# Softmax division by 32x32 block transpositions on VectorE, and one job a score step, in two relative attention layers

### Which function is being tuned?

```python
qkv = (x @ w_qkv + b_qkv)                       # q, k, v: (B * 12, 1024, 16)
attn = einsum('bqd,bkd->bqk', q * scale, k)
rel_h = einsum('bhwc,hkc->bhwk', r_q, Rh)       # per query: 32 row terms
rel_w = einsum('bhwc,wkc->bhwk', r_q, Rw)       # and 32 column terms
attn = attn + rel_h[..., :, None] + rel_w[..., None, :]
attn = softmax(attn, axis=-1)
out = einsum('bqk,bkd->bqd', attn, v)
return out @ w_proj + b_proj
```

### What was edited?

The division by the softmax sums used four transpositions on TensorE of the output (`sel`), a reciprocal, a widening copy on GpSimd, four transpositions back of the inverses (`inv`) and a product. It becomes two 32x32 block transpositions on VectorE with a reciprocal and a product between them. ScalarE's copy of `O` is gone with it. The projection of V is made in two halves. Each step has one job (step 13 also has an empty slot), and the relative rows move from steps 6, 7, 9 and 11 to steps 8 to 11.

```diff
-    JOBS = {0: ("qk0",), 1: ("sel1",), 2: ("qk1",), 3: ("inv1", "v"), 4: ("nm10",), 5: ("nm11",), 6: ("wo10", "rel0"),
-            7: ("rel1",), 8: ("wo11",), 9: ("rel2",), 10: ("sel0",), 11: ("rel3", "inv0"), 12: ("nm00",), 13: ("wo00", "nm01"),
-            14: ("wo01",), 15: ("pad",)}
+    JOBS = {0: ("qk0",), 1: ("qk1",), 2: ("v0",), 3: ("v1",), 4: ("nm10",), 5: ("nm11",), 6: ("wo10",), 7: ("wo11",),
+            8: ("rel0",), 9: ("rel1",), 10: ("rel2",), 11: ("rel3",), 12: ("nm00",), 13: ("pad", "nm01"), 14: ("wo00",),
+            15: ("wo01",)}
...
         # GpSimd, unit()
-                if before is not None:
-                    widen(upto(u, "sel1", "dve"), MOVES * (u + 2) if more else MOVES * UNITS)
                 if more:
                     for half in range(2):
                         separate(u + 2, half, upto(u, f"qk{half}", "dve"))
-                    permute(u + 2, 0, upto(u, "rel0", "dve"), 2 * u)
                 if before is not None:
                     for m in range(2):
                         store(before, 1, m, upto(u, f"wo1{m}", "act"))
                 pool.dma_start(wo_sb[:], w["wo"][hg]).then_inc(wo_loaded, 16)
                 if more:
-                    permute(u + 2, 1, upto(u, "rel1", "dve"), 2 * u)
-                widen(upto(u, "sel0", "dve"), MOVES * (u + 2) + MOVES // 2 if more else MOVES * UNITS)
-                if more:
-                    for r in range(2, 4):
-                        permute(u + 2, r, upto(u, f"rel{r}", "dve"), 2 * u + 1)
+                    for r in range(4):
+                        permute(u + 2, r, upto(u, f"rel{r}", "dve"))
...
         # TensorE
-            def tail(u, half, which, to, ready):
-                if which == "sel":
-                    pe.wait_ge(o_out, 2 * u + half + 1)
-                    alone(pe)
-                    for c in range(4):
-                        last = nc.tensor.transpose(T[:, to, P * c:P * c + P], OSB[:, P * c:P * c + P], ident_sb[:])
-                elif which == "inv":
-                    pe.wait_ge(widened, 2 * u + half + 1)
-                    alone(pe)
-                    for c in range(4):
-                        last = nc.tensor.transpose(T[:, to, P * c:P * c + P], inverse_wide[:, P * c:P * c + P], ident_sb[:])
...
+            def tail(u, half, m, to):
+                if m == 0:
+                    pe.wait_ge(normed, 4 * (2 * u + half) + 4)
+                    pe.wait_ge(wo_loaded, 16 * (u + 1))
+                alone(pe)
+                nc.tensor.matmul(T[0:HALF, to], wo_sb[:, m * HALF:(m + 1) * HALF], OSB[:], start=True, stop=True
+                                 ).then_inc(t_ready, 1)
...
         # VectorE
+            def turn(half):
+
+                eng.wait_ge(pv_done, CHUNKS * (half + 1))
+                need(eng, normed, 4 * half)
+                alone(eng)
+                nc.vector.transpose(turned[:], O[:]).then_inc(normed, 1)
+
+            def invert(half):
+                eng.wait_ge(normed, 4 * half + 1)
+                nc.vector.reciprocal(inverse[:], turned[:, DIM:BANK:Q]).then_inc(normed, 1)
+
+            def divide(half):
+                eng.wait_ge(normed, 4 * half + 2)
+                here = turned[:].rearrange("p (t x) -> p t x", x=Q)
+                nc.vector.tensor_tensor(here, here, inverse[:].unsqueeze(2).to_broadcast([P, 4 * G, Q]), ALU.mult
+                                        ).then_inc(normed, 1)
+
+            def turn_back(half):
+                eng.wait_ge(normed, 4 * half + 3)
+                u, odd = divmod(half, 2)
+                if half:
+                    eng.wait_ge(t_ready, upto(u, "wo11" if not odd else "wo01", "pe"))
+                alone(eng)
+                nc.vector.transpose(OSB[:], turned[:]).then_inc(normed, 1)
...
             def body(u, par):
                 for s in range(STEPS):
                     w_, _, m = maxed(u, par, s)
                     if not (is_last(u) and s >= STEPS - AHEAD):
-                        for pr in range(2):
-                            row_max(w_, m, pr)
+                        row_max(w_, m, 0)
+                    half = 2 * u - 1 + s // CHUNKS
+                    if half >= 0:
+                        if s % CHUNKS == 0:
+                            turn(half)
+                            invert(half)
+                        elif s % CHUNKS == 1:
+                            divide(half)
+                        elif s % CHUNKS == 2:
+                            turn_back(half)
+                    if not (is_last(u) and s >= STEPS - AHEAD):
+                        row_max(w_, m, 1)
...
         # ScalarE
-            def outputs(u, half):
...
-                nc.scalar.copy(OSB[:], O[:]).then_inc(o_out, 1)
```

More of the change, by code:

```diff
@@ L914, in attend_rel @@
     AT = {n: i for i, n in enumerate(ORDER)}
-    BY_DVE = ("sel0", "sel1", "inv0", "inv1", "qk0", "qk1", "v", "nm00", "nm01", "nm10", "nm11")
+    BY_DVE = ("qk0", "qk1", "v0", "v1", "nm00", "nm01", "nm10", "nm11")
     BY_BOTH = ("rel0", "rel1", "rel2", "rel3")
-    TAIL1 = {"sel1", "inv1", "wo10", "wo11"}
-    MADE = {"qk0", "qk1", "v", "rel0", "rel1", "rel2", "rel3"}
+    TAIL1 = {"wo10", "wo11"}
+    MADE = {"qk0", "qk1", "v0", "v1", "rel0", "rel1", "rel2", "rel3"}
     SKIP = {0: TAIL1, UNITS - 2: MADE, UNITS - 1: MADE | {"nm00", "nm01"}, UNITS: set(ORDER) - TAIL1}
-    START = [(n, v) for v in range(2) for n in ("qk0", "qk1", "v", "rel0", "rel1", "rel2", "rel3")] + [("nm00", 0)]
-    START += [("nm01", 0), ("pad", 0), ("pad", 0)]
+    START = [(n, v) for v in range(2) for n in ("qk0", "qk1", "v0", "v1", "rel0", "rel1", "rel2", "rel3")]
+    START += [("nm00", 0), ("nm01", 0)]
     assert len(START) % RING == 0
@@ L990, in attend_rel @@
         inverse = sb("inverse", [P, 4 * G])
-        inverse_wide = sb("inverse_wide", [P, BANK])
+        turned = sb("turned", [P, BANK])
         ident_sb = sb("ident", [P, P])
@@ L1018, in attend_rel @@
         pv_done = sem("pv_done")
-        o_out = sem("o_out")
+        normed = sem("normed")
         permuted = sem("permuted")
@@ L1022, in attend_rel @@
         v_placed = sem("v_placed")
-        widened = sem("widened")
         wo_loaded = sem("wo_loaded")
@@ L1115, in section @@
                 if bring:
-                    sp.wait_ge(t_dve, upto(u, "v", "dve"))
+                    sp.wait_ge(t_dve, upto(u, "v1", "dve"))
                     alone(sp)
@@ L1138, in opening @@
                 lines(0, begun("qk1", 0, "dve"))
-                sp.wait_ge(t_dve, begun("v", 0, "dve"))
+                sp.wait_ge(t_dve, begun("v1", 0, "dve"))
                 alone(sp)
@@ L1150, in opening @@
                 lines(1, begun("qk1", 1, "dve"))
-                sp.wait_ge(t_dve, begun("v", 1, "dve"))
+                sp.wait_ge(t_dve, begun("v1", 1, "dve"))
                 alone(sp)
@@ L1196, in separate, with permute @@
                                         ).then_inc(split, 1)
-            def permute(v, r, ready, wide=0):
+            def permute(v, r, ready):
                 pool.wait_ge(t_dve, ready)
@@ L1203, in permute @@
                     pool.wait_ge(split, SPLITS * (v + 1))
-                need(pool, widened, wide)
                 alone(pool)
@@ L1215, in permute @@
                         nc.gpsimd.tensor_copy(dst, src).then_inc(permuted, 1)
[L1217 to L1222, removed]
             def store(b, half, m, ready):
@@ L1232, in place @@
                 need(pool, permuted, MOVES * (v + 1) if not isinstance(v, int) or v else 0)
-                pool.wait_ge(t_dve, begun("v", v, "dve") if isinstance(v, int) and v < 2 else upto(v - 2, "v", "dve"))
+                pool.wait_ge(t_dve, begun("v1", v, "dve") if isinstance(v, int) and v < 2 else upto(v - 2, "v1", "dve"))
                 need(pool, pv_done, STEPS * (v - 1))
@@ L1280, in _ @@
                         unit(hg, b, b % 2, b - 1, False, b < IMAGES - 1)
-            widen(upto(UNITS, "sel1", "dve"), MOVES * UNITS)
             for m in range(2):
@@ L1365, in values @@
                 if kc == 0:
-                    need(pe, o_out, 2 * u + qh)
+                    need(pe, normed, 4 * (2 * u + qh) - 3)
                     pe.wait_ge(v_placed, u + 1)
@@ L1380, in project, with project_v @@
                 last.then_inc(t_ready, 1)
-            def project_v(to):
+            def project_v(half, to):
                 alone(pe)
-                for kc in range(CHUNKS):
+                for c in range(CHUNKS // 2):
+                    kc = CHUNKS // 2 * half + c
                     for k in range(2):
-                        last = nc.tensor.matmul(T[:, to, 64 * kc:64 * kc + 64], X[:, k, P * kc:P * kc + P],
+                        last = nc.tensor.matmul(T[:, to, 64 * c:64 * c + 64], X[:, k, P * kc:P * kc + P],
                                                 wv_sb[:, k], start=k == 0, stop=k == 1)
@@ L1439, in job @@
                     project(u + 2, int(n[2]), to)
-                elif n == "v":
```

(36 more changed lines are left out.)

### What did one profiled run look like?

How to read it: one execution, slowest core, us unless ns; L and a number is a source line. 1 busy time by engine, 2 the same in 40 slices (tenths; PEclk the granted TensorE clock), 3 DMA queues, 4 the chain that set the end, 5 groups by cost and what they waited for, 6 DMA issues and landing times. The chain is left out here.

```text
span 8043.7 us, 157230 instructions
## 1 busy us (share of the span) xinstructions
PE 7011.3 (87%) x56704; PEld 4290.7 (53%) x56704; DVE 4978.2 (62%) x7151; ACT 3803.5 (47%) x7049; POOL 2019.4 (25%) x2407
## 2 busy tenths in 40 slices
PE   3999999999877899469999999997776799999999
PEld 2555555555555556345555555553332466666665
DVE  4555555555555666445555555554888577777776
ACT  0444444444522555224444444443111577777777
POOL 3344344334220000043443443441111000000000
PEclk7999999999988989779999999998766899999999
DMA  7776776776459756477667667664222555455453
GB/s 160 154 140 122 139 136 117 138 140 122 88 178 216 133 110 122 103 163 141 124 129 142 126 124 140 133 123 96 77 72 72 138 124 136 121 130 130 120 135 88
DMA packets 500587, 1025.92 MB, mean 128 GB/s; under 512 B 80391, under 2 KB 276680, under 8 KB 460568
## 3 DMA queue, kind: packets, MB, share of 16 engines
q1 hardware_dynamic: 452694, 932.07, 53.5%
q0 software_dynamic: 47360, 86.53, 6.6%
HBM read 670.94 MB, written 358.93 MB: 128 GB/s over the span
## 5 line engine op out<-in xcount | busy, mean ns | idle before, releaser
L1512 DVE TENSOR_REDUCE a_nmp<-a_S 128x2 f32<-128x1024 f32 x1536 | 1878.8, 1224 | 1153.3 <-PE a_S L1357 1139.9
L1616 ACT ACTIVATE a_PROB<-a_T 128x512 f32<-128x512 f32 x3072 | 1667.7, 595 | 1750.0 <-PE a_T L1336 1742.5
L1215 POOL CAST a_RF<-a_RL 32x512 fp32r<-32x512 f32 x1536 | 1297.7, 845 | 1138.5 <-DVE a_RL L1540 1046.6
L2397 DVE CUSTOM_DVE_ANT_0 a_X<-a_S,a_mask 128x1024 f32<-128x1024 f32 x768 | 916.9, 1222 | 466.0 <-PE a_S L2293 462.3
L2440 ACT ACTIVATE a_PROB<-a_T 128x512 f32<-128x512 f32 x1536 | 836.3, 602 | 291.6 <-PE a_T L2307 291.6
L1332 PE MATMUL a_T<-a_QW,a_KW 64*128 64x512 f32 x3072 | 799.5, 513 | 181.1 <-ACT a_PROB L1616 108.2
L1332 PEld LDWEIGHTS a_T<-a_QW,a_KW 64*128 64x128 f32 x3072 | 309.5, 190 | 1161.0 <-issue 1157.9
L1370 PE MATMUL a_O<-a_PROB,a_V 128*32 128x512 f32 x6144 | 898.8, 660 | 2.5 <-ACT a_PROB L1616 2.5
L2307 PE MATMUL a_T<-a_ident,a_X 128*128 128x128 f32 x6144 | 827.4, 278 | 3.7
L2307 PEld LDWEIGHTS a_T<-a_ident,a_X 128*128 128x128 f32 x6144 | 671.2, 141 | 201.3 <-issue 183.1
L1357 PEld LDWEIGHTS a_S<-a_KV,a_QV 64*128 64x128 f32 x6144 | 650.2, 199 | 120.8
(11 more groups left out here) (178 smaller groups left out, 9248.2 us busy)
## 6 DMA issues: line engine op xcount, KB each, us to landing
a_QV<-a_part_rows SPq DMA_DIRECT2D x384, 256.0 KB, 7.7
a_rel_rows<-a_RF SPq DMA_DIRECT2D x96, 1024.0 KB, 9.2
a_K<-part_rows SPq DMA_DIRECT2D x576, 128.0 KB, 4.1
a_part_rows<-a_part SPq DMA_DIRECT2D x48, 1024.0 KB, 16.9
a_QV<-a_part_rows SPq DMA_DIRECT2D x384, 128.0 KB, 8.2
a_QV<-a_rel_rows SPq DMA_DIRECT2D x384, 128.0 KB, 7.9
a_QW<-a_rel_rows SPq DMA_DIRECT2D x192, 256.0 KB, 9.9
a_mask<-L_mask SPq DMA_DIRECT2D x48, 1024.0 KB, 8.6
```

The lines of the kernel that those rows point to most:

```text
L1215: nc.gpsimd.tensor_copy(dst, src).then_inc(permuted, 1)
L1512: nc.vector.tensor_reduce(nmp[:, qh, c, 2 * pr:2 * pr + 2, kh], S[:, pr], AX.X, ALU.max).then_inc(s_done, 1)
L1616: nc.scalar.activation(PROB[:, s % PRING, 2 * pr + sd], T[:, slot(("st", s, pr, sd))], ACT.Exp).then_inc(t_act, 1)
L2397: nc.vector.tensor_tensor_reduce(out=X[:, v % 2, c, g], in0=S[:, sd].rearrange("p a b -> p (a b)"), in1=mask[:, n % 2, g, c], scale=1.0, s ...
```

### What were the times without the change?

| what | value |
|---|---|
| time, median of 3 runs | 8049.05 us (8048.15 to 8069.13) |
| span of the profiled execution | 8043.7 us |
| busy: TensorE, its weight loads | 7011.3 us (87%), 4290.7 us |
| busy: VectorE, ScalarE, GpSimd | 4978.2, 3803.5, 2019.4 us |
| 800 to 1000 us (layer 0): TensorE, VectorE, ScalarE, GpSimd busy | 188.41, 117.91, 94.24, 78.43 us |
| the same: granted TensorE clock, DMA share | 0.97, 0.76 |
| 4400 to 4600 us (layer 2): TensorE busy, granted clock | 184.99 us, 0.93 |

### What did the forecast say?

TensorE's own work and waits were taken to bound the relative layers' units; 2.0 + 1.9 + 0.9 + 1.7 = 6.5 us a unit, less 0.7, gives 5.8 over about 46 units: 267 us, so 7782 us (7700 to 7875).

### Did it help?

The edit saved 3.1% of the run time.

The changed kernel took 7803.12 us (median of 4 runs, 7794.04 to 7812.01) against 8048.77 us before (median of 4). The ratio is 0.9687, 95% interval 0.967 to 0.9704: 246 us or 3.1% faster. The profiled execution of the changed kernel took 7810.67 us with a span of 7808.9 us.

The account below looks back on a forecast made before the run.

Parts of the forecast that it names:

- the clock: TensorE, relative layers: the clock dips behind the first relative job's wait and would stop; part of an estimated 1.7 us a unit.
- what comes back: Relative rows' store leaves about 6 us later in its unit, so loads land just as step 4 needs them: 0.7 us lost.
- The removed transpositions: TensorE, relative layers: four jobs of four transpositions a unit go, each delaying the next by 0.49 us; 2.0 us a unit.
- The waits: TensorE waits removed a unit: query lines 1.9 us, scores behind doubled jobs 0.9, jobless step and clock an estimated 1.7.
- strongest way to no gain: Permutations, store and loads land 7 us or more late, become a unit's limit and give back everything: near 8080 us.
- The long wait: TensorE's first relative job waits for late query lines, 1.9 us a unit; two steps later they should be there.

### Why was the prediction right, and where it missed?

The forecast was 7782 us and the kernel took 7803 us, so the direction and most of the size were right. Two of its steps missed, the clock and what comes back, and that the total came within 21 us is in part luck. A unit here is one image and four heads in a relative layer. The main cause is that TensorE, which sets the pace of the relative layers, stopped waiting: in the 1710 us of layer 0 from 290 to 2000 us its idle time fell from 103 to 20 us, 4.2 us a unit. The work taken off it came second, about 2.3 us a unit. The clock then took 2.2 us a unit back. Work is what is left of a unit without its idle time and without what the lower clock cost; the rounding of the clock leaves about 0.4 us open in each.

**The removed transpositions.** The prediction gave 2.0 us a unit for four jobs of four transpositions. Measured was about 2.3 us (work of 76.5 against 74.2 us a unit). That TensorE lost work and that the new VectorE work costs nothing was right: TensorE has no wait for VectorE from 300 to 2000 us. The Trainium skill, page "VectorE: DVE Perf Modes", section "The three transpose paths", says that VectorE's transposition works in 32x32 blocks only and so serves some layouts. This kernel is such a case, as each head's outputs and sum fill one block of 32 rows. The block transposition of 128x512 took 0.71 us out of PSUM and 0.70 us out of SBUF.

**The waits.** The prediction gave 1.9 us a unit for the first relative job's wait for its query lines, 0.9 us for scores behind a step with two jobs, and part of an estimated 1.7 us for a step without a job, where TensorE waited for the exponentials. Both named waits went to zero, and idle time fell by 4.2 us a unit. Waits for ScalarE, mostly for the exponentials, fell from 43.1 to 19.8 us in 1700 us, which is 1.2 us a unit of the estimated 1.7. With only the division changed, the first relative job's wait grew from 40.1 to 52.4 us in 1700 us, idle time stayed at 5.1 us a unit and the kernel took 7963 us. With only the places changed that wait all but vanished, idle time fell from 5.2 to 2.1 us a unit and the kernel took 7930 us. The kernel before took 8038 us beside both. So neither half explains the result alone.

**The clock, the first step that failed.** The prediction had put a gain into its 1.7 us, saying that the clock dips behind the long wait and would no longer. No such gain came. Over the stretch the granted clock went down, from 0.95 to 0.92, and its cost went up from 4.3 to 6.5 us a unit. The long wait went, but in the changed kernel the clock falls behind that same relative job without it. In 20 units of layer 0 every fall, before the change and after it, follows a relative job, 24 matmuls of 16 rows each. Before the change 44 of 80 such jobs were followed by a fall, after it 76 of 80. With 22 of the 24 matmuls left out none was, and a step took 4.12 us instead of 6.95 us. The Trainium skill, page "TensorE: Matmul & The Clock Gate", Part 1, says that the throttled state is the default and that activity releases it, and gives the two states as 1.2 and 2.4 GHz. The trace shows two such levels (a pair of score matmuls at 0.63 and 0.39 us). The rule of thumb of the Trainium skill, same page, "HAM oscillation", is to leave no long idle gaps. Here the clock also fell with TensorE busy for 4.00 of 4.00 us. What is not shown is why a relative job is followed by a fall more often in the changed kernel. Placing the jobs side by side may be a part of it: with the new places and the old division it was 57 of 80 jobs, and in two kernels with separate jobs 46 and 47. But those two had long waits, and part of their lower clock began there. So no run separates the two.

**What comes back.** The prediction took off 0.7 us a unit, because the permutations, the store and the loads of the relative rows would end about 6 us later in a unit and hit the scores of step 4. That was the second step that failed: the store left 71.4 us into its unit instead of 74.4, so 3.0 us sooner. The permutations did start later, 42.2 us into the unit instead of 38.0. But they then ran without a gap, and the last relative job had stood at step 11 before as well. No wait for the loads stands at step 4 in layer 0, and only 3.6 us in 1600 us of layer 2. But the chain is close. With the relative rows at steps 7, 9, 11 and 12, and with the store of the output projection at step 8 ahead of the permutations, the same scores waited 28.1 us in 1700 us and the kernel took 7991 us. With 22 of 24 matmuls left out of each relative job they waited 53.6 us, and a unit got no shorter than 79.6 us. So the strongest way to no gain that the prediction named, this chain as the new limit, does appear in variants of the kernel, and the change stayed on the near side of it.

**The sum.** 5.8 us a unit over 46 units was forecast, 267 us. The 40 units in mid-layer gained 4.5 us each, 181 us, where the forecast had 232 us for them. The other 54 us of the profiled 235 us came where the forecast counted little: 25 us in the opening units of the two layers, 29 us from the last placement of V in each layer onwards. In those last units no relative job lowers the clock; with the division alone they gained 23 us of the 29. So too much was forecast for a full unit and too little for the ends of the layers, and the two misses partly cancelled.

### What carries over to other kernels?

Cutting work from the engine that sets the pace pays in full only if what it waits for is there in time too. Here the cut alone lengthened the wait for a transfer and gave 75 us; moving the jobs alone gave 108 us, and both together 246 us. Look at the granted clock in short stretches and not only over the span: it can fall behind a packet of tiny matmuls while the engine shows as fully busy. And before moving a job, read the queue behind it: a store one step later held up 29 us of permutations on the same engine, in a kernel that took 7991 us instead of 7803.

### What did the runs show of the hardware?

The product of 128x512 by inverses, a VectorE instruction with two SBUF inputs, took between 0.68 and 1.75 us, median 1.29, over 96 runs, while the block transpositions beside it never left 0.70 to 0.72 us. Two of them in one unit (timeline of VectorE, and of GpSimd at the first):

```profile
1025.21 1.45 DVE L1511 TENSOR_TENSOR a_turned<-a_turned,a_inverse 128x512 f32<-128x512 f32 x1
...
1063.56 0.71 DVE L1511 TENSOR_TENSOR a_turned<-a_turned,a_inverse 128x512 f32<-128x512 f32 x1
```

```profile
1024.83 1.28 POOL L1194 TENSOR_TENSOR a_part<-a_whole,a_part 128x512 fp32r<-128x512 f32 x1
```

The slow one runs beside GpSimd's subtraction. The Trainium skill, page "GPSIMD Engine Reference", section "Specifications", says that GpSimd shares its SBUF interfaces with VectorE and names instructions with two SBUF inputs. The trace agrees: the 42 products that ran beside that subtraction took 1.35 to 1.75 us, and the 10 that ran with GpSimd idle took 0.68 to 0.69 us. The second row above runs beside a permutation on GpSimd; the 44 such products took 0.68 to 1.36 us, median 0.81. It cost the kernel nothing that the trace shows, since TensorE has no wait for VectorE here.
